# Causal mask of a second attention's maxima: from products with an identity to 28 spare rows of the score product

### Which function is being tuned?

```python
# x: [16, 256, 128] float32
x = x + attn_a(layernorm(x))      # one head of 128, not causal
x = x + moe(layernorm(x))         # 8 experts, top 2, capacity, plus a shared expert
x = x + attn_b(layernorm(x))      # the change acts here
x = x + moe(layernorm(x))         # same form and weights as above

def attn_b(encodings):            # 16 heads of 8
    qkv = (encodings @ attn_W + attn_b).reshape(b, n, 16, 24).transpose(0, 2, 1, 3)
    q, k, v = split(qkv, 3, axis=-1)
    scores = einsum('bhki,bhqi->bhkq', k, q) / sqrt(8)
    mask = arange(n)[:, None] <= arange(n)[None, :]
    scores = where(mask, scores, -10000.0)
    prob = softmax(scores, axis=2)
    out = einsum('bhkq,bhkl->bhql', prob, v)
    return out @ out_W + out_b
```

### Which lines change?

The 28 rows 100 to 127 of `bdk` and `qc` now hold powers of two, such that their product is zero for an allowed key and a very large negative number for a later one. The score product over the first 128 rows then contains the mask, and the product with the identity goes. The two wider score products are split: keys 0 to 127 use rows 0 to 95 alone, keys 128 to 255 all rows. The maxima of four heads now lie side by side, in rows 96 to 99, and the ones that meet them in `bdk` too. ScalarE's copy of the maxima overwrites all 32 rows, so each sequence's mask rows of `qc` are loaded again from DRAM. GpSimd builds the patterns at the start of the program, and transfers spread them. The diff, cut to its core:

```diff
+STEP, SPAN = 27, 5
+QUERY_EXP, KEY_EXP = 52, -61
...
             # SP, restack(t, par)
                 sp.dma_start(qk_rows[par], qks[:, par, :, :, :].bitcast(F32)).then_inc(rows_stored, 16)
+                need(sp, S.c_done, 3 * GRP * (n - 1))
+                sp.dma_start(qc[96:P, par, :, :].bitcast(F32), mask_rows.unsqueeze(1).broadcast_to([32, GRP, SEQ])).then_inc(q_in, 16)
                 sp.wait_ge(rows_stored, 16 * t + 16)
-                need(sp, S.c_done, 3 * GRP * (n - 1))
...
             # SP, start of the program
-            sp.wait_ge(S.const_pool, N_CONST_POOL)
+            sp.wait_ge(S.key_mask, KEY_MASK_STEPS)
+            src = bdk[96:P, 0, 0, :, :].bitcast(F32).rearrange("p j t -> p (j t)").unsqueeze(1)
             for par in range(2):
-                for j in range(4):
-                    r = 96 + HD * j
-                    sp.dma_start(bdk[r:r + 1, par, :, j, :].bitcast(F32), oT[0:1, :, :]).then_inc(S.bdk_ones, 16)
+                sp.dma_start(bdk[96:P, par, 1 - par:GRP, :, :].bitcast(F32).rearrange("p g j t -> p g (j t)"),
+                             src.broadcast_to([32, GRP - 1 + par, 4 * SEQ])).then_inc(S.key_mask_in, 16)
+            sp.wait_ge(S.query_mask, SPAN + 1)
+            sp.dma_start(mask_rows, qc[96:P, 0, 0, :].bitcast(F32)).then_inc(S.query_mask_out, 16)
+            sp.wait_ge(S.query_mask_out, 16)
...
             # GpSimd, start of the program
-            const(pool.memset(cmask[:, :].bitcast(F32), 0.0))
...
-            const(pool.memset(oT[0:1, :, :], 1.0))
-            const(pool.affine_select(out=cmask[:, :], in_=cmask[:, :], compare_op=ALU.is_ge, fill=MASKED,
-                                     base=0, pattern=[[-1, P]], channel_multiplier=1))
+            def key_masks():
+                rows = bdk[96:P, 0, 0, :, :].rearrange("p j (a k) -> p (j a) k", a=2)
+                n = 0
+                def step(ins):
+                    nonlocal n
+                    n += 1
+                    ins.then_inc(S.key_mask, 1)
+                    pool.wait_ge(S.key_mask, n)
+                step(pool.memset(rows.bitcast(F32), -2.0 ** (KEY_EXP + STEP * SPAN)))
+                for m in range(SPAN, 0, -1):
+                    step(pool.affine_select(out=rows, in_=rows, compare_op=ALU.is_ge, pattern=[[0, 8], [1, P]], channel_multiplier=-SPAN,
+                                            base=4 * SPAN - m, fill=-2.0 ** (KEY_EXP + STEP * (m - 1)) if m > 1 else 0.0))
+                step(pool.affine_select(out=rows, in_=rows, compare_op=ALU.is_ge, pattern=[[0, 8], [0, P]], channel_multiplier=1,
+                                        base=-4, fill=0.0))
+                for j in range(4):
+                    step(pool.affine_select(out=bdk[96:P, 0, 0, j, :], in_=bdk[96:P, 0, 0, j, :], compare_op=ALU.not_equal,
+                                            pattern=[[0, SEQ]], channel_multiplier=1, base=-j, fill=1.0))
+            def query_masks():
+                rows = qc[96:P, 0, 0, :].rearrange("p (a q) -> p a q", a=2)
+                pool.memset(rows.bitcast(F32), 0.0).then_inc(S.query_mask, 1)
+                for l in range(SPAN):
+                    pool.wait_ge(S.query_mask, l + 1)
+                    pool.affine_select(out=rows, in_=rows, compare_op=ALU.not_equal, pattern=[[0, 2], [1, P]], channel_multiplier=-SPAN,
+                                       base=4 * SPAN - l, fill=2.0 ** (QUERY_EXP - STEP * l)).then_inc(S.query_mask, 1)
+            pool.wait_ge(S.const_pool, N_CONST_POOL)
+            key_masks()
+            query_masks()
+            pool.wait_ge(S.query_mask, SPAN + 1)
...
             # TensorE, pass1(t, par, g, k)
-                q = qc[0:96, par, g, qt * P:qt * P + P]
+                q = qc[:, par, g, qt * P:qt * P + P]
                 if k == 0:
-                    pe.matmul(bk[:, :], q, bdk[0:96, par, g, :, 0:P], start=True, stop=False)
-                    m = pe.matmul(bk[:, :], ident_r[:, :], cmask[:, :].unsqueeze(1).broadcast_to([P, 4, P]),
-                                  start=False, stop=True)
+                    m = pe.matmul(bk[:, :], q, bdk[:, par, g, :, 0:P], start=True, stop=True)
                 else:
-                    pe.matmul(bk[:, :], q, bdk[0:96, par, g, 2 * k - 2:2 * k, :], start=True, stop=False)
-                    m = pe.matmul(bk[:, :].rearrange("p (j k) -> p j k", j=2)[:, :, P:SEQ], ident_r[:, :],
-                                  cmask[:, :].unsqueeze(1).broadcast_to([P, 2, P]), start=False, stop=True)
+                    halves = bk[:, :].rearrange("p (j k) -> p j k", j=2)
+                    heads = bdk[:, par, g, 2 * k - 2:2 * k, :]
+                    pe.matmul(halves[:, :, 0:P], q[0:96], heads[0:96, :, 0:P], start=True, stop=True)
+                    m = pe.matmul(halves[:, :, P:SEQ], q, heads[:, :, P:SEQ], start=True, stop=True)
...
             # VectorE, max_b(t, par, g, k)
-                dst = negp[:, g % 2, c0:c0 + 32].rearrange("p (j r) -> p j r", r=8)[:, first:first + heads, 0]
+                dst = negp[:, g % 2, c0 + first:c0 + first + heads]
```

More of the change, by code:

```diff
@@ L37 @@
 TINY = 1.1920928955078125e-07
-MASKED = -1e30
+STEP, SPAN = 27, 5
+QUERY_EXP, KEY_EXP = 52, -61
 SHARED_SCALE = 0.1
@@ L94, in build @@
         qk_rows = nc.dram_tensor("qk_rows", [2, P, 2, 2, SEQ], F32).ap()
+        mask_rows = nc.dram_tensor("mask_rows", [32, SEQ], F32).ap()
         bank = [ctx.enter_context(nc.psum_tensor(f"bank{k}", [P, 512], F32)) for k in range(8)]
@@ L174, in build @@
         negp = sb("negp", [P, 2, P])
-        cmask = sb("cmask", [P, P], F32R); ident_r = sb("ident_r", [P, P], F32R)
         qkv_w = sb("qkv_w", [P, HEADS, 3, HD]); w3 = sb("w3", [P, 3, HEADS, HD]); ow = sb("ow", [P, D])
@@ L197, in build @@
         S.bdk_zeroed = sem("bdk_zeroed")
-        S.bdk_ones = sem("bdk_ones")
+        S.key_mask = sem("key_mask")
+        S.key_mask_in = sem("key_mask_in")
+        S.query_mask = sem("query_mask")
+        S.query_mask_out = sem("query_mask_out")
         S.ln_stats = sem("ln_stats")
@@ L301, in build @@
         out_rows = out.rearrange("b (h p) d -> p (b h) d", p=P)
-        N_CONST_POOL = 19
+        N_CONST_POOL, KEY_MASK_STEPS = 16, 11
         block = ctx.enter_context(nc.Block())
@@ L395, in restack @@
                 need(sp, k_in, 16 * 12 * t)
-                need(sp, q_in, 48 * t)
+                need(sp, q_in, 64 * t)
                 sp.dma_start(qk_rows[par], qks[:, par, :, :, :].bitcast(F32)).then_inc(rows_stored, 16)
+                need(sp, S.c_done, 3 * GRP * (n - 1))
+                sp.dma_start(qc[96:P, par, :, :].bitcast(F32), mask_rows.unsqueeze(1).broadcast_to([32, GRP, SEQ])).then_inc(q_in, 16)
                 sp.wait_ge(rows_stored, 16 * t + 16)
-                need(sp, S.c_done, 3 * GRP * (n - 1))
                 rows = qk_rows[par].rearrange("(g r) a b t -> r g a b t", g=GRP)
@@ L421, in _ @@
             sp.wait_ge(S.rows_zeroed, 16)
-            sp.dma_start(bdk[:, :, :, :, :].bitcast(F32).rearrange("p a g j t -> p (a g j t)"), y_rows.rearrange("(p r) d -> p (r d)", p=P)
-                         ).then_inc(S.bdk_zeroed, 16)
+            sp.dma_start(bdk[0:96, :, :, :, :].bitcast(F32).rearrange("p a g j t -> p (a g j t)"),
+                         y_rows.rearrange("(p r) d -> p (r d)", p=P)[0:96]).then_inc(S.bdk_zeroed, 16)
             sp.wait_ge(S.bdk_zeroed, 16)
-            sp.wait_ge(S.const_pool, N_CONST_POOL)
+            sp.wait_ge(S.key_mask, KEY_MASK_STEPS)
+            src = bdk[96:P, 0, 0, :, :].bitcast(F32).rearrange("p j t -> p (j t)").unsqueeze(1)
             for par in range(2):
-                for j in range(4):
-                    r = 96 + HD * j
-                    sp.dma_start(bdk[r:r + 1, par, :, j, :].bitcast(F32), oT[0:1, :, :]).then_inc(S.bdk_ones, 16)
+                sp.dma_start(bdk[96:P, par, 1 - par:GRP, :, :].bitcast(F32).rearrange("p g j t -> p g (j t)"),
[3 more added lines that the diff above has]
+            sp.wait_ge(S.query_mask_out, 16)
             sp.wait_ge(S.slots_zeroed, 16)
@@ L464, in _ @@
             const(pool.memset(base_row[:, :], 0.0))
-            const(pool.memset(cmask[:, :].bitcast(F32), 0.0))
             const(pool.memset(neg_half[:, :], -0.5))
-            pool.wait_ge(S.const_pool, 5)
+            pool.wait_ge(S.const_pool, 4)
             const(pool.affine_select(out=ident[:, :], in_=ident[:, :], compare_op=ALU.not_equal, fill=1.0,
@@ L476, in _ @@
             const(pool.memset(base_row[0:2, 0:E], 1.0))
-            pool.wait_ge(S.const_pool, 10)
+            pool.wait_ge(S.const_pool, 9)
             const(pool.iota(base_row[0:1, 0:E], [[-CAP, E]], base=-CAP, channel_multiplier=0, allow_small_or_imprecise_dtypes=True))
@@ L484, in _ @@
             const(pool.memset(xr[:, :, D + 1:XR], 0.0))
-            const(pool.memset(oT[0:1, :, :], 1.0))
-            const(pool.affine_select(out=cmask[:, :], in_=cmask[:, :], compare_op=ALU.is_ge, fill=MASKED,
```

(26 more changed lines are left out.)

### What did one profiled run look like?

One profiled execution on the slowest core, in us unless ns is written; L12 is line 12 of the kernel. 1 busy time (PEld: TensorE's weight loads), 2 busy tenths in 40 slices (PEclk: granted clock), 3 DMA queues, 4 the chain that ended last, 5 costly groups with the idle time before them and its releaser, 6 DMA issues. The chain is left out here.

```text
span 876.9 us, 18482 instructions
## 1 busy us (share of the span) xinstructions
PE 768.2 (88%) x6344; PEld 687.8 (78%) x6344; DVE 502.0 (57%) x1594; ACT 444.6 (51%) x1135; POOL 434.5 (50%) x549
## 2 busy tenths in 40 slices
PE   5876765799999999789999999999858699999995
PEld 4765654799999998567777777777658599999994
DVE  4765453435444435667779889867635335444437
ACT  2433333244444443476877777776634244444456
POOL 4264557315555553043444776766654335555540
PEclk8997868899999999899999999999988899999999
DMA  7970101113342313422332343223010214323229
GB/s 272 323 306 24 36 32 52 61 33 96 98 120 90 92 54 107 135 94 74 95 123 73 101 121 106 78 97 97 18 39 25 66 51 118 99 85 103 79 64 250
DMA packets 78163, 87.40 MB, mean 100 GB/s; under 512 B 12744, under 2 KB 66602, under 8 KB 77944
## 3 DMA queue, kind: packets, MB, share of 16 engines
q1 hardware_dynamic: 67872, 68.60, 25.3%
q0 software_dynamic: 9216, 17.34, 5.8%
q10 hardware_dynamic: 984, 0.29, 0.1%
HBM read 48.59 MB, written 39.65 MB: 101 GB/s over the span
## 5 line engine op out<-in xcount | busy, mean ns | idle before, releaser
L1183 ACT ACTIVATE hT<-bank,bias_T 128x256 f32<-128x256 f32 x448 | 175.4, 474 | 239.2 <-PE bank L827 186.3
L553 POOL DMA_INDIRECT y_rows<-yo,row_cur x160 | 157.5, 985 | 161.4 <-DVE yo L1690 121.4
L1778 DVE TENSOR_REDUCE negp<-bank 128x2 f32<-128x512 f32 (+1 forms) x192 | 129.8, 686 | 59.9 <-PE bank L895 38.0
L848 PE MATMUL bank<-w_s,hT 128*128 128x128 f32 x1280 | 155.9, 275 | 0.0
L538 POOL DMA_INDIRECT x_slots<-xr,slot_u x128 | 128.6, 1004 | 51.3 <-issue 33.5
L848 PEld LDWEIGHTS bank<-w_s,hT 128*128 128x128 f32 x1280 | 150.0, 192 | 0.0
L595 POOL TENSOR_SCALAR_AFFINE_SELECT pt<-pt 128x512 f32<-128x512 f32 x128 | 85.8, 691 | 114.1 <-ACT pt L1244 113.9
L827 PE MATMUL bank<-xT_hl,w_hl 128*128 128x256 f32 x960 | 135.0, 290 | 6.4 <-DVE xT_hl L1567 3.7
L1244 ACT ACTIVATE pt<-bank 128x512 f32<-128x512 f32 x192 | 107.7, 596 | 59.2 <-PE bank L917 54.7
L827 PEld LDWEIGHTS bank<-xT_hl,w_hl 128*128 128x128 f32 x960 | 120.4, 191 | 8.3 <-issue 5.2
L1690 DVE TENSOR_TENSOR yo<-bank,b_b 128x256 f32<-128x256 f32 x80 | 33.9, 424 | 151.9 <-PE bank L848 114.3
(11 more groups left out here) (207 smaller groups left out, 1280.0 us busy)
## 6 DMA issues: line engine op xcount, KB each, us to landing
xg<-x_slots SPq DMA_DIRECT2D x80, 136.0 KB
w_s<-in_L_ffn_w SPq DMA_DIRECT2D x32, 256.0 KB
qk_rows<-qks SPq DMA_DIRECT2D x16, 512.0 KB, 4.1
bdk<-qk_rows SPq DMA_DIRECT2D x192, 32.0 KB
qc<-qk_rows SPq DMA_DIRECT2D x48, 128.0 KB
x_slots<-xg SPq DMA_DIRECT2D x1, 5440.0 KB, 21.0
y_rows<-xg SPq DMA_DIRECT2D x1, 4096.0 KB
bdk<-y_rows SPq DMA_DIRECT2D x1, 4096.0 KB
```

The costliest lines, as they stand in the source:

```text
L553: pool.indirect_dma_start(y_rows, bass.IndirectOffsetOnAxis(ap=row_cur[:, g % ROWS, j:j + 1], axis=0), yo[:, g % RING, j, :], None, bounds ...
L848: m = pe.matmul(yb(w, l)[:, j * P:(j + 1) * P], hT[:, w % 2, f, j * P:(j + 1) * P], wt[:, f, :], start=(f == 0), stop=(f == FT - 1))
L1183: a = act.activation(hT[:, w % 2, f, :], HB[2 * (w % 2) + f // 2][:, (f % 2) * 256:(f % 2) * 256 + 256], ACT.Silu, bias=bias_T[:, b0 + f:b ...
L1778: dve.tensor_reduce(dst, AB[(g + k) % 2][:, :].rearrange("p (j k) -> p j k", j=heads), AX.X, ALU.max, negate=True).then_inc(S.amax_done, 1)
```

### What were the times without the change?

| quantity | value |
|---|---|
| median of three runs | 876.37 us (874.64 to 884.01) |
| profiled execution, its own time | 878.73 us |
| its span in the profile | 876.9 us |
| busy share of TensorE, VectorE, ScalarE, GpSimd | 88%, 57%, 51%, 50% |
| mean granted TensorE clock over the span | 0.945 of full |
| maxima `negp<-bank` (VectorE, 192) | 129.8 us, 686 ns each |
| score products with `bdk`, 512 columns (TensorE, 128) | 63.4 us, 495 ns each |
| exponentials `pt<-bank` (ScalarE, 192) | 107.7 us, 596 ns each |
| causal selects `pt<-pt`, 128x512 (GpSimd, 128) | 85.8 us, 691 ns each |

### Did it help?

Change in run time: +0.79%.

The changed kernel takes 883.92 us (median of 42 runs, 877.62 to 891.46) against 876.67 us before (42 runs): the ratio is 1.0079, 95% interval 1.0063 to 1.0095, so it is about 7 us slower. The profiled execution took 879.64 us, span 877.9 us, so it shows a run from the quick end of that range.

What follows compares the result with a forecast made beforehand. The prediction took TensorE to set the second attention's pace, with VectorE closing in at once. From 876.4 us it took 19 us of gain and added 11 us of setup: about 868 us, between 854 and 882 us.

Steps and rivals of the forecast that it cites:

- The setup: Program start: GpSimd's pattern steps before the first layer norm's root delay first attention by some 10 us; 11 us counted.
- The failed step: Second attention: each of 64 groups of four heads gets 0.3 us shorter, 19 us in all.
- The saving on TensorE: Second attention: removed mask products take 0.48 us per group off TensorE, 31 us if TensorE alone counted.
- The rival that was named: Second attention: VectorE and exponentials hold groups at 4.2 us; 3 us gained, 12 us setup: about 885 us; no chance given.

### Why was the prediction wrong?

It said 868 us (854 to 882 us) as the sum of a gain of 19 us in the second attention and a loss of 11 us at the start. The time was 883.92 us, against 876.67 us before.

**The main cause.** The GpSimd steps that build the mask patterns stand ahead of the first layer norm's root and cost more than the removed products gave. The same steps alone, put into the kernel before, cost 11.9 us (ratio 1.0149). The only removed product that shortens the path, the mask of each group's third score product, is worth 4.4 us alone by the medians (ratio 0.9934). 11.9 - 4.4 = 7.5 us; measured are 7.25 us. That the sum comes so close is partly luck: both parts were timed on a quicker chip, and their intervals are 8 to 18 us and 3 to 8.5 us.

**The setup was right.** The forecast counted on a loss of 11 us at the start: a first root at 18 to 20 us and some 10 us of delay that nothing absorbs. The root's line began at 17.51 us, VectorE waited 12.54 us for it, the first attention's folded weights came 9.2 us later, and the second attention began 9.4 us later. With the same steps spread over GpSimd's idle stretches between later roots, it began at 361.0 us, as before (360.7 us), and the kernel took 872.17 us, ratio 0.9933.

**The failed step** is "I count on 0.3 us per group, 19 us", for the 64 groups of four heads in the second attention. The saving on TensorE was sized well (0.48 us per group in the timeline; the engine's busy time fell 28.7 us of 64 x 0.48 = 31), but it was taken as time of the group because TensorE looked 97% busy. Measured are 0.1 us per group: 268.1 to 261.8 us from first to last maximum. What paces the groups is a loop through the queues of three engines: third score product and last part of the second pass on TensorE, exponential on ScalarE, selects on GpSimd, values on TensorE, then the next third score product. Of a group's three masks only the third, 0.12 us, lies in it. Leaving the other two masks out (0.36 us per group) changed the stage from 268.1 to 268.2 us; leaving out that one alone gave 262.2 us. TensorE's freed time became waiting: in 200 us of the stage its products were busy 193.85 us before and 179.07 us after, and they waited 10.5 instead of 1.9 us for the selects and 6.1 instead of 1.1 us for ScalarE's copy of the finished outputs.

The Trainium skill says in Perfetto Trace Analysis, Identifying the Most-Contended Engine, that busy time of products is a poor measure of how near TensorE is to its roofline, and that the busy share of weight loads (and flops) tells more. The trace agrees: in 400 to 600 us of the kernel before products were busy 193.85 of 200 us, weight loads 152.19, and 0.36 us per group could be taken out for nothing.

**The rival that was named** ended at 885 us, near the measured time, with VectorE and the exponentials holding the group at 4.2 us. That its number is near is chance: it had 3 us of gain, where 4.4 us were timed and 6.3 us read from the profiles, and it named the wrong holder. The group took 4.09 us (261.8 / 64), but neither VectorE nor the exponentials held it: with the selects cut to 8 of 128 columns, the stage of the changed kernel fell to 242.3 us with all maxima and exponentials in place. In that form the masks' removal shortens the stage by 13.1 us (255.4 to 242.3), twice what it brought here.

**Left open.** The two profiles show the second attention 9.4 us later and 6.3 us shorter, and so a loss of 3.1 us; the 42 timed runs show 7 us. The profile after (879.64 us) is one of the quicker runs, the one before (878.73 us) is above its median. With the setup steps alone the second attention began only 6.6 to 8.1 us later, though the time grew by 11.9 us. So a part of the loss arises behind the start, and where is not shown. The granted clock may have a share: its mean over the span was 0.94 in the quicker half of the changed kernel's runs and 0.935 in the slower half.

### What carries over to other kernels?

Where engines run in fixed order, write down the loop that leads from one turn's instruction over the other queues to the same instruction of the next turn, and count only what the change takes from that loop; an engine that shows 97% busy can still be held by such a loop. One-time setup on an engine that also serves the first stage belongs into that engine's idle time: here moving 17 steps behind later roots, 3 to 17 us on, turned this change from 0.8% slower to 0.7% faster.

### What did the runs show of the hardware that was not expected?

In the kernel before TensorE's products left only 6.15 of 200 us unfilled, and yet cutting GpSimd's selects, which are not on TensorE, shortened the second attention from 268.1 to 255.4 us. With the cut selects the same products filled 198.43 of 200 us. By an estimate from these shares they filled 4.06 us of a group before (0.969 of 268.1 / 64) and 3.96 us then (0.992 of 255.4 / 64), so about half of the gain of 0.2 us per group came out of time that TensorE's records had shown as busy.

The wait for the selects stood in the weight loads' rows (8.9 us) more than in the products' (1.9 us). A weight load can run ahead of its product, so its wait begins while older products still run. In the kernel before, one set of weight loads shows 0.33 us of waiting and its products none:

```profile
503.42 0.59 PEld L936 LDWEIGHTS bank<-pt,v_ext 128*32 128x32 f32 x16 [0.33 <-POOL pt L595]
503.42 0.86 PE L936 MATMUL bank<-pt,v_ext 128*32 128x256 f32 x16
```

The granted clock held its full level, 2.4 GHz (1.00 in 500 to 550 us), while TensorE's busy time fell from 48.34 to 43.72 us of 50. It did not hold it throughout: in the changed kernel TensorE had no product for 1.59 us before 496.15 us, waiting for ScalarE's copy of the outputs, and the granted clock was 0.61 in 496 to 498 us and 0.53 in 498 to 500 us, near the lower level of 1.2 GHz, before it was back at 1.00. In the kernel before it was 1.00 throughout 400 to 600 us.
